# Expert parts of a chained transformer kernel: the order of the tiles, the tile table, the gates and the loads of expert numbers

### What does this kernel compute?

```
gate = softmax(xf @ gate_w + gate_b); topv, topi = top_k(gate, 2); topv /= topv.sum(-1)
moe0, expert e:  y = relu(xf @ w1[e] + b1[e]) @ w2[e] + b2[e]
moe1, expert e:  y = (silu(xf @ wg[e]) * (xf @ wu[e])) @ wd[e]
out = sum over the two chosen experts of share * y;   x = x + out
```

### What was edited?

- The tile table is ordered by rounds: the first tile of every expert that has rows, then the second of every expert, and so on; unused numbers at the end point to blank rows.
- Each tile has a third number, after how many chunks of scatters all of its rows are there. Scatters signal one of two semaphores by chunk (`s_sent[c % 2]`); POOL waits for a chunk's landings after the first half of the next chunk's scatters and then raises `s_ready`. SP waits per tile for its number on the first 15 tiles, and for all four chunks from the 16th on.
- The table is made with TensorE: each partition p stands for round p / 8 and an expert; constants that say so (`tile_constants`, `tile_rows`) are made ahead in mamba and linear. After the counts: a comparison, a prefix sum by a triangular matmul, and three matmuls that move expert, row and chunk number to their places.
- Routing moves forward: choose(1) and exponentials(1) into mamba, with turn(1) and gate(1) two row tiles sooner; in linear choose(0), slots_of(0) and the gates of chunks 0 and 1, while the bias adds onto x go from DVE to POOL. In the block of the experts ranks follow later gates, and slots_of(3) comes after the table. No scatter of moe1 is sent before its block, and of moe0 four, as before.
- Expert and row numbers are fetched four ahead at first (LEAD) and then one per tile, at the end of an iteration for the tile three later. There are ten output buffers where there were six.

```diff
@@ mamba: PE, ACT, DVE
+                    if (c, i) == (3, 0):
+                        r.turn(pe, 1)
                     if (c, i) == (3, 2):
-                        r.turn(pe, 1)
+                        r.gate(pe, 1)
...
-            r.gate(pe, 1)
...
             r.take_turned(act, 1)
+            r.exponentials(act, 1)
...
             r.prepare(dve)
+            r.tile_constants(dve)
             add_ffn(0)
...
             add_ffn(1)
-            r.slots_of(dve, 0)
             dve.wait_ge(f_cp, 2)
             r.stats(dve, 1)
+            r.slots_of(dve, 0)
+            r.normalise(dve, 1)
             add_ffn(2)
-            r.normalise(dve, 1)
             dve.wait_ge(f_cp, 3)
             r.stats(dve, 2)
+            r.choose(dve, 1)
             add_ffn(3)
+            dve.wait_ge(f_cp, 4)
@@ class Routing
+    def tile_constants(self, dve):
+
+        k, v, E, T, step = self.k, self.k.nc.vector, self.k.E, self.k.T, self.step
+        reach, number = self.reach[:, 0:T], self.reach[:, T:T + 1]
+        step(v.tensor_scalar(reach, k.step[:, 0:T], float(E), self.place[:, 0:1], ALU.mult, ALU.is_le))
+        step(v.tensor_reduce(number, reach, AX.X, ALU.add))
...
                 k.nc.gpsimd.indirect_dma_start(k.slots[self.name], index, self.rows[j][:, i, :], None)\
-                    .then_inc(self.s_sent, 16)
...
+                    .then_inc(self.s_sent[c % 2], 16)
+
+    def arrived(self, pool, c):
+
+        pool.wait_ge(self.s_sent[c % 2], 16 * 2 * CT * (c // 2 + 1))
+        pool.sem_inc(self.s_ready, 1)
@@ experts
-    NB, NY, NH, GROUP = 12, 6, 3, 13
+    NB, NY, NH, LEAD = 12, 10, 3, 4
@@ SP
-                sp.wait_ge(s_table, 2)
+                sp.wait_ge(s_table, 1)
+                dynamic = 15
+                rows_of = dict(enumerate(values(ENGINE.SP, 1, 0, LEAD, slots.shape[0] - P)))
                 for i in range(NT):
-                    if i % GROUP == 0:
-                        rows_of = values(ENGINE.SP, basei, i, slots.shape[0] - P)
-                    if i == 0:
-                        sp.wait_ge(r.s_sent, 16 * 2 * T)
+                    if i >= LEAD:
+                        rows_of[i] = values(ENGINE.SP, 1, i, 1, slots.shape[0] - P)[0]
+                    if i < dynamic:
+                        sp.wait_ge(r.s_ready, sp.value_load(table[0:1, 2, i:i + 1], min_val=1, max_val=C))
+                    else:
+                        sp.wait_ge(r.s_ready, C)
                     sent_out(sp, i - NB)
@@ POOL
-                if first:
-                    r.scatter(pool, first - 1, CT // 2, CT)
-                for c in range(first, C):
+                r.scatter(pool, 0, sent, sent + 1)
+                r.power(pool, 3)
+                r.scatter(pool, 0, sent + 1, CT)
+                for c in range(1, C):
                     r.scatter(pool, c, 0, CT // 2)
-                    if c + 2 < C:
-                        r.power(pool, c + 2)
+                    r.arrived(pool, c - 1)
                     r.scatter(pool, c, CT // 2, CT)
+                r.arrived(pool, C - 1)
@@ PE
+                if chosen == 2:
+                    r.ranks(pe, 1)
+                r.turn(pe, 2)
+                r.gate(pe, 2)
+                if chosen < 2:
+                    r.ranks(pe, 1)
+                r.turn(pe, 3)
+                r.gate(pe, 3)
+                r.ranks(pe, 2)
+                r.ranks(pe, 3)
                 pe.wait_ge(r.s_pick, C + 1)
-                nc.tensor.matmul(bank[5][:, 0:E], k.onesb[:], r.before[:, C, :], start=True, stop=True).then_inc(r.s_rank, 1)
+                nc.tensor.matmul(counts, k.onesb[:], r.before[:, 1:C + 1, :].rearrange("p c e -> p (c e)"),
+                                 start=True, stop=True).then_inc(s_found, 1)
+                pe.wait_ge(s_asked, OVER)
+                nc.tensor.matmul(found[:, 0:1], k.tri[:], overb[:], start=True, stop=True).then_inc(s_found, 1)
+                pe.wait_ge(s_asked, AT_TILE)
+                for j in range(3):
+                    last = nc.tensor.matmul(found[0:1, P + j * NT:P + (j + 1) * NT], about[:, j:j + 1], at_tile[:],
+                                            start=True, stop=True)
+                last.then_inc(s_found, 1)
...
                     if 0 <= i - 1:
-                        if i > 1 and (i - 1) % GROUP == 0:
-                            experts_of.update(enumerate(values(ENGINE.PE, whoi, i - 1, E - 1), i - 1))
                         down(i - 1)
+                    if LEAD <= i + 3 < NT:
+                        experts_of[i + 3] = values(ENGINE.PE, 0, i + 3, 1, E - 1)[0]
@@ DVE
+                r.stats(dve, 3)
+                if chosen < 2:
+                    r.choose(dve, 1)
+                r.normalise(dve, 2)
+                r.slots_of(dve, 1)
+                r.normalise(dve, 3)
+                r.choose(dve, 2)
+                r.slots_of(dve, 2)
+                r.choose(dve, 3)
+                v.nop().then_inc(r.s_pick, 1)
...
+                v.scalar_tensor_tensor(table[:], row, FAR, r.unused[:, :, 0:NT], ALU.add, ALU.min).then_inc(s_table, 1)
+                r.slots_of(dve, 3)
...
+                    if LEAD <= i + 3 < NT:
+                        experts_of[i + 3] = values(ENGINE.DVE, 0, i + 3, 1, E - 1)[0]
@@ linear: POOL, PE, DVE
+                pool.wait_ge(s_row_kept, 1)
+                for c in range(C):
+                    if c == C - 1:
+                        r.power(pool, 0)
+                    tiles = k.X[:, c * CT:(c + 1) * CT, :]
+                    nc.gpsimd.tensor_tensor(tiles, tiles, bias_row[:, None, :].to_broadcast([P, CT, P]), ALU.add).then_inc(s_xb, 1)
                 r.power(pool, 1)
+                r.power(pool, 2)
...
+                r.turn(pe, 0)
                 r.gate(pe, 0)
+                r.turn(pe, 1)
+                r.gate(pe, 1)
+                r.ranks(pe, 0)
...
+                add(0)
+                r.stats(dve, 0)
+                add(1)
+                r.stats(dve, 1)
+                r.normalise(dve, 0)
+                add(2)
+                r.stats(dve, 2)
+                r.normalise(dve, 1)
+                r.choose(dve, 0)
+                add(3)
+                r.slots_of(dve, 0)
```

More of the change, by code:

```diff
@@ L1244, in gate @@
             pe.wait_ge(self.g_w, 16 * len(self.gates))
-        if c == 1:
+        if c == 1 and not self.gated:
             pe.wait_ge(self.s_slot, 1)
@@ L1361, in experts @@
         warm = sb("warm", [P, 1])
[L1362 to L1367, removed]
+        over, overb, limit = sb("over", [P, 1]), sb("overb", [P, 1], BF16), sb("limit", [P, 1])
+        mine, upto = sb("mine", [P, C, E]), sb("upto", [P, C])
+        late, about, number = sb("late", [P, C]), sb("about", [P, 3]), sb("number", [P, 1])
+        at_tile, table = sb("at_tile", [P, NT]), sb("table", [1, 3, NT], U32)
         xg = sb("xg", [P, NB, ROW])
@@ L1402, in sent_out, with values @@
                 engine.wait_ge(s_out[i % NY], 16 * (i // NY + 1))
-        def values(engine, table, i, top_value):
-            reason = "counted up to the number of tiles, and the expert is held below their number"
+        def values(engine, row, i, m, top_value):
+            reason = "made on the chip from counts of rows, within these bounds for any routing"
             return nc.values_load_multi_w_load_instructions(
-                table[0:1, i:min(i + GROUP, NT)], engines=[engine], min_val=0, max_val=top_value,
+                table[0:1, row, i:i + m], engines=[engine], min_val=0, max_val=top_value,
                 skip_runtime_bounds_check_because=reason)[1]
@@ L1584, in _ @@
-                per_tile = lambda a: a[:, :, None].to_broadcast([P, E, T])
-                step(v.tensor_copy(total[:], bank[5][:, 0:E]))
-                step(v.tensor_scalar(base[:, 0:T], k.step[:, 0:T], float(P), None, ALU.mult))
-                step(v.tensor_tensor(over[:], per_tile(total), base[:, None, 0:T].to_broadcast([P, E, T]), ALU.is_gt))
-                step(v.tensor_reduce(tiles[:], over[:], AX.X, ALU.add))
-                step(v.tensor_copy(ends[:, 0:1], tiles[:, 0:1]))
-                for e in range(1, E):
-                    step(v.tensor_tensor(ends[:, e:e + 1], ends[:, e - 1:e], tiles[:, e:e + 1], ALU.add))
@@ L1592, in _ @@
-                at = k.step[:, 0:NT]
-                step(v.tensor_tensor(past[:], every(ends, NT), at[:, :, None].to_broadcast([P, NT, E]), ALU.is_le))
-                step(v.tensor_tensor(used[:], past[:], every(tiles, NT), ALU.mult))
-                step(v.tensor_reduce(who[:], past[:], AX.X, ALU.add))
-                step(v.tensor_reduce(gone[:], used[:], AX.X, ALU.add))
-                step(v.tensor_tensor(left[:], at, gone[:], ALU.subtract))
-                step(v.tensor_scalar(left[:], left[:], float(P), None, ALU.mult))
@@ new lines, in _ @@
+                step(v.tensor_reduce(about[:, 2:3], late[:], AX.X, ALU.add))
+                dve.wait_ge(s_found, NUMBERS)
```

(10 more changed lines are left out.)

141 lines of the change are left out of this document (75 added, 66 removed).

### What did one profiled run look like?

The page is one execution under the profiler, slowest core; times in us unless marked ns, Lnnn a source line. Parts: engine busy times, 40 slices in busy tenths (PEclk is TensorE's granted clock), DMA queues, the critical chain, the costliest instruction groups (busy, mean ns, idle before and its releaser), DMA issues. The chain is left out here.

```text
span 1358.3 us, 25046 instructions
## 1 busy us (share of the span) xinstructions
PE 1079.5 (79%) x8292; PEld 708.4 (52%) x8292; DVE 881.0 (65%) x2989; ACT 685.8 (50%) x1268; POOL 559.6 (41%) x740
## 2 busy tenths in 40 slices
PE   8877777778189553299936999969977999899998
PEld 3222232336188553299934777744434777654544
DVE  6799999976455456377549888843648878840201
ACT  4786656644044301133206888737856888541221
POOL 4489988853633314544426444100025555100000
PEclk9799999998599765599978999989997999999999
DMA  2997000002422206211120000020612000000000
GB/s 63 206 202 126 0 1 0 1 0 71 140 61 57 92 7 219 70 41 44 37 74 1 2 3 3 2 53 6 203 47 89 3 2 3 2 1 0 16 0 16
DMA packets 85742, 66.77 MB, mean 49 GB/s; under 512 B 15102, under 2 KB 70412, under 8 KB 85612
## 3 DMA queue, kind: packets, MB, share of 16 engines
q1 hardware_dynamic: 79916, 53.65, 17.3%
q0 software_dynamic: 4544, 9.38, 1.9%
q10 hardware_dynamic: 1152, 2.10, 0.4%
HBM read 36.52 MB, written 28.59 MB: 48 GB/s over the span
## 5 line engine op out<-in xcount | busy, mean ns | idle before, releaser
L1076 POOL TENSOR_TENSOR hC<-h,Cs 128x1024 f32<-128x1024 f32 x64 | 150.8, 2356 | 35.3 <-DVE h L973 34.7
L786 PE MATMUL bank<-hC,ident 128*128 128x512 f32 x256 | 128.1, 624 | 45.1 <-POOL hC L1076 43.0
L973 DVE TENSOR_TENSOR_SCAN h<-bank,state,dBx 128x512 f32<-128x512 f32 x128 | 157.3, 1271 | 2.2
L1457 POOL DMA_INDIRECT moe_answers<-moe_yw,moe_xg x78 | 83.7, 1073 | 128.9 <-DVE moe_yw L1634 70.9
L2608 DVE CUSTOM_DVE_ANT_0 decay_below<-bank,decay_q_mask 128x256 bf16<-128x256 f32 x256 | 97.3, 419 | 23.3 <-PE bank L2420 22.4
L786 PEld LDWEIGHTS bank<-hC,ident 128*128 128x128 f32 x256 | 44.9, 192 | 103.9 <-POOL hC L1076 67.1
L2608 DVE CUSTOM_DVE_ANT_0 window_below<-bank,window_q_mask 128x192 bf16<-128x192 f32 x256 | 80.3, 353 | 28.6 <-PE bank L2420 27.0
L2548 ACT ACTIVATE decay_pb<-bank 128x512 f32<-128x512 f32 x128 | 76.2, 598 | 33.5 <-PE bank L2435 32.6
L885 ACT ACTIVATE bank<-dt,A 128x512 f32<-128x512 f32 x128 | 83.2, 683 | 18.7 <-DVE h L973 17.4
L1528 PE MATMUL bank<-moe_xgT,moe_wac 128*128 128x128 f32 x624 | 86.4, 284 | 6.5 <-issue 4.0
L1543 PE MATMUL bank<-moe_wd,moe_hT 128*128 x624 | 83.2, 278 | 5.7 <-DVE moe_hT L1621 2.5
(11 more groups left out here) (482 smaller groups left out, 2797.2 us busy)
## 6 DMA issues: line engine op xcount, KB each, us to landing
moe_slots<-blank SPq DMA_DIRECT2D x16, 1040.0 KB, 16.9
deep_rows<-token_weights SPq DMA_DIRECT2D x32, 256.0 KB, 3.9
moe_xg<-moe_slots SPq DMA_DIRECT2D x78, 65.0 KB, 1.9
moe_wa<-in_moe_w SPq DMA_DIRECT2D x2, 2048.0 KB, 9.7
moe_back<-moe_answers SPq DMA_DIRECT2D x8, 256.0 KB, 5.3
moe_back<-moe_answers ACTq DMA_DIRECT2D x8, 256.0 KB, 6.0
moe_wu<-in_moe_wu SPq DMA_DIRECT2D x1, 2048.0 KB, 15.4
deep_w<-in_deep_w SPq DMA_DIRECT2D x3, 512.0 KB, 6.5
```

Of the source, the lines that this page charges most:

```text
L786: last = nc.tensor.matmul(sum_bank(hh)[:], k.ident[:], hC[:, u % 2, hh, :], start=(n == 0), stop=(n == NS - 1))
L973: v.tensor_tensor_scan(h[:, u % 2, hh, :], decay_bank(u, hh)[:], dBx[:, u % 2, hh, :], state[:, n, hh:hh + 1], ALU.mult, ALU.add).then_inc ...
L1076: g.tensor_tensor(hC[:, u % 2], h[:, u % 2], Cs[:, u % 2, None, :].to_broadcast([P, H, CW]), ALU.mult).then_inc(q_hC, 1)
L1457: nc.gpsimd.indirect_dma_start(answers, bass.IndirectOffsetOnAxis(index, 0), yw[:, i % NY, :], None)\
```

### What were the times without the change?

| | us |
|---|---|
| median of three runs | 1362.14 |
| lowest and highest run | 1360.49, 1362.29 |
| profiled execution, first to last instruction | 1358.3 |
| moe0: start of its block to the end of its tile loop | 331.5 to 463 |
| moe1: start of its block to the end of its tile loop | 519 to 692 |

### What did the forecast say?

Bound: the first tile load waits for all 32 scatters, then TensorE bounds the tile loops. Starts -32.3, boundaries -15.8, single fetches +14.8 give -33.3: 1362.1 to 1328.8 us, range 1312 to 1347.

### Faster or slower?

New time over old: 0.9646, so faster.

The changed kernel takes 1313.4 us (median of 4 runs, 1312.8 to 1314.7) against 1361.9 for the kernel before, run beside it: ratio 0.9646, 95% interval 0.9629 to 0.9663. That is 48.5 us less, inside the range given (1312 to 1347) and near its lower end: it is the value of rival 2 (1314), not the forecast's 1329. The profiled execution spans 1311.7 us, 46.6 less than before; its own time was 1313.43, so a run's time lies 1.7 us above its span, and what is more than that in the 3.8 between the median and the profile of before is one execution against others.

A forecast was written before the change was run, and what follows sets the result against it.

The forecast's parts named there:

- rival 2: TensorE in the tile loops: fetches are hidden in its queue, their term falls from 14.8 to 0, 1314 us; chance 0.14.
- the forecast: Whole kernel, the likeliest case: 1328.8 us, given as 1329 among the rivals; chance 0.66.
- the single fetches: Both tile loops: one fetch per tile costs TensorE 0.20 us on 74 intervals, +14.8 us, bounds 0 and +40.
- The forecast's own range: Whole kernel: 1318 to 1340 us, from 5 us less at each start and 0.05 either way on the fetch.
- The starts: Head of both expert parts: tiles start before the scatters end, 15.2 us earlier in moe0, 17.1 in moe1, -32.3 together.
- The boundaries: Both tile loops: the excess of 9.9 and 5.9 us where 13 numbers are fetched at once goes, -15.8.
- The rest at nothing: Bias adds on POOL (else 1.4 us), tile_constants in DVE's waits (else 1.5 each part), moved Exp: no cost.
- load 12: moe0's loop: it waits for POOL's first answer, goes at 375.3, is in at 377.2; hidden with 1.0 us to spare.
- rival 3: Start of the loops: scatters and answers stretch beside DVE's weight copies, load 12 is late, 1332 up to 1344 us; chance 0.09.
- mamba's end: Before moe0: with choose(1) and gate(1) moved there, the last add ends 1.6 us late, taken between 0 and 3.
- linear's end: Before moe1: with routing work moved there, the part ends at 523.1, 4.4 us late; POOL's first scatter stays about 524.9.

The follow-up runs named there:

- The fetches of eight numbers: The changed kernel with each of TensorE's single fetches made a fetch of eight numbers, one of them used: 1347.0 us.
- the run with the unused fetches: The changed kernel with three more, unused numbers fetched on TensorE's queue after each single fetch; these were not in the program that ran: 1314.0 us.

### Why was the prediction right, and where it was not?

The time lay in the range because the range took in rival 2, which had a chance of 0.14. The forecast itself was 15.4 us too high, and one term, the single fetches, makes up nearly all of that. The forecast's own range, 1318 to 1340, does not follow from its bounds either: 5 us less gain at each start and 0.05 either way on 74 fetches give 1325 to 1342.5.

**The starts** were forecast at -32.3 and came as -17.15 - 16.41 = -33.6. That is closer than its steps deserve, by the luck of errors that cancel. In moe0 chunk 2 was posted at 352.3, not 355.7: the 16 scatters between POOL's entry and the post were counted as if POOL's order were its time, but the post follows the landing of chunk 2's own. Against that, from load to matmuls took 5.9 and not 4.5 (in moe1 7.4 and not 6.7). In moe1 POOL began 2.0 sooner than I had it (measured from moe0's last tile), and the post came 28.7 after that and not 26.9, since the landing took 6.8 us beside decay's loads (without them the post came after 23.8). The table was earlier than forecast (349.3 against 351.7 in moe0; in moe1 it was there at 518.6) and nowhere the last to come.

**The boundaries** were forecast at -15.8; with groups put back the time rises by 16.7, and the two loops, which hold this term and the next, fell by 8.85 + 6.75 = 15.6. Alone on the old kernel the single fetches take 15.3 off the two loops and 12.4 off the time.

**The single fetches** are the step that failed: +14.8 forecast, about 0 measured. The intervals stayed at 1.90 and 2.79, by the prediction's own sign rival 2, and not at the 2.0 to 2.1 and 2.9 to 3.0 of the forecast; no gap for "issue" of TensorE is left in either loop, so the restart for which the term was doubled is not seen. I divided the visible gap by 13 and took twice that for each tile. But a gap is what is left of a fetch after the cover, and the cover comes off each fetch, not off each number. The trace of before had both numbers, 3.13 for the fetch and 1.46 for the gap, so a cover of some 1.7 us, more than five times a single fetch of 0.30; the prediction used only the gap. The fetches of eight numbers then put the cover at 1.26 a tile in moe0 and 1.76 in moe1. Rival 2's argument against itself ("the gaps are there at all, so PE does not run far ahead") was the same mistake.

**The rest at nothing** held, except for load 12. I gave it 1.0 us to spare and it was late by 0.83. POOL let 2.1 us pass between its last scatter and the first answer, at its last post, where I had 1.7; load 12 went out at 375.8 and not 375.3 and took 2.5 us to land and not 1.9; and tile 12 was wanted at 377.5 and not 378.2. So rival 3's place was right, and its price was small here (about 1 us); with posts moved up it costs 5.0 us in the loop. Its cause was not the one I gave, though: moe0's scatters took 0.96 us (median, longest 1.09) and did not stretch. The Trainium skill, "SBUF — State Buffer", section SBUF: two separate sides, has DMAs of GpSimd wait for a VectorE copy; here answers took up to 1.48 us in moe1 and 0.98 in moe0, far from the page's 3100 ns; whether VectorE's copies are the cause, no run shows, and nothing waited for them.

**mamba's end** (its last add) came 1.7 later (1.6 forecast); **linear's end**, measured from moe0's last tile to the first weight load of moe1, 3.2 later (4.4 forecast).

### What carries over to other kernels?

A stall that you see is a cost less its cover; before you share it out over smaller pieces, find the cost itself in the trace and subtract the cover from each piece. Before you move a signal to an earlier place in a queue, look for what it waits: here it was a landing, and what helped in moe1 was to keep other transfers out of its way, not to ask sooner. When work starts sooner, the next thing that it needs from the same engine (here POOL's answers, through the input buffers) becomes the margin to watch.

### What did the runs show of the hardware that I had not expected?

- The queue of TensorE covered a register fetch of 1.00 us in each tile without a gap for "issue"; of one of 1.99 it covered 1.26 in the mean in tiles of 1.90 us and 1.76 in tiles of 2.79.
- A VectorE fetch of 0.96 us ran beside the instruction issued just ahead of it (from 390.3, the instruction from 390.58).
- Scatters of moe1 whose landing was posted 1.7 us after the last of them took 6.8 beside eight loads of 64 KB.
- POOL's queue made a post at 518.8 that stands behind four scatters, the last of which started at 521.29.
- A hole of 3.22 us in a busy TensorE was followed by 3 us at a granted clock of 0.50, the lower level (1.2 GHz); a hole of 0.83, and one of 1.49 in the run with the unused fetches, were not.
